# Four later modulation tables moved between the steps of the first layer, with a rounded two-piece spread

**Trace summary.** The page is one execution under the profiler, slowest core; times in us unless marked ns, Lnnn a source line. Parts: engine busy times, 40 slices in busy tenths (PEclk is TensorE's granted clock), DMA queues, the critical chain, the costliest instruction groups (busy, mean ns, idle before and its releaser), DMA issues.

```text
span 248.2 us, 3069 instructions; the slowest of 8 cores (247.1 to 248.2 us)
## 1 busy us (share of the span) xinstructions
PE 238.7 (96%) x1195; PEld 194.0 (78%) x1195; DVE 133.8 (54%) x243; ACT 86.3 (35%) x148; POOL 65.8 (27%) x64
## 2 busy tenths in 40 slices
PE   5979999999999999999999999999999999999992
PEld 4725888628888888877899999888888888888892
DVE  5768343559879932593527423435996273226231
ACT  3204878630011444711048952444301124540000
POOL 5104589903100140045028783060030000000000
PEclk9989999999999999999999999999999999999999
DMA  5999999179940486000130440211000004000211
GB/s 103 286 342 292 287 329 318 69 234 280 202 174 3 182 220 201 3 0 0 31 140 3 169 172 0 95 49 38 0 0 0 3 0 170 0 3 10 77 42 50
DMA packets 11924, 28.38 MB, mean 114 GB/s; under 512 B 1111, under 2 KB 2407, under 8 KB 10880
## 3 DMA queue, kind: packets, MB, share of 16 engines
q1 hardware_dynamic: 11216, 26.81, 34.4%
q0 software_dynamic: 512, 1.12, 2.3%
q10 hardware_dynamic: 176, 0.21, 0.3%
HBM read 22.82 MB, written 5.83 MB: 115 GB/s over the span
## 4 chain that ended last, share of the span: by engine, by line
PE 90%; DMA 5%; DVE 2%; SPq 1%; ACT 1%; issue 0%; DVEq 0%
PE ps_h L954 12%; PE ps_o L962 12%; PE ps_h L955 12%; PE ps_h L956 12%; PE ps_o L964 11%; PE ps_o L963 11%; DMA early<-in_L_cond_ffada_w 5%; PE ps_x L928 2%; PE ps_x L898 2%; PE ps_h L1025 2%; PE ps_o L1041 2%; PE ps_o L1039 2%; PE ps_h L1027 2%; PE ps_h L1026 2%; PE ps_o L1040 2%; DVE xhat L672 1%
## 5 line engine op out<-in xcount | busy, mean ns | idle before, releaser
L591 DVE TENSOR_TENSOR h_lo<-whole,h_hi 128x512 fp32r<-128x512 f32 (+1 forms) x40 | 29.2, 729 | 59.1 <-ACT h_hi L445 56.9
L962 PE MATMUL ps_o<-w_hi,h_hi 128*128 128x512 f32 (+1 forms) x128 | 50.6, 395 | 0.0
L954 PE MATMUL ps_h<-y_hi,w_hi 128*128 128x512 f32 x128 | 50.1, 392 | 0.0
L956 PE MATMUL ps_h<-y_hi,w_lo 128*128 128x512 f32 x128 | 49.8, 389 | 0.0
L955 PE MATMUL ps_h<-y_lo,w_hi 128*128 128x512 f32 x128 | 49.8, 389 | 0.0
L964 PE MATMUL ps_o<-w_hi,h_lo 128*128 128x512 f32 (+1 forms) x128 | 49.1, 384 | 0.0
L963 PE MATMUL ps_o<-w_lo,h_hi 128*128 128x512 f32 (+1 forms) x128 | 49.0, 383 | 0.0
L444 ACT ACTIVATE whole<-ps_h,b_all 128x512 f32<-128x512 f32 (+1 forms) x40 | 26.1, 652 | 57.0 <-PE ps_h L956 47.5
L956 PEld LDWEIGHTS ps_h<-y_hi,w_lo 128*128 128x128 f32 x128 | 24.0, 188 | 5.1
L954 PEld LDWEIGHTS ps_h<-y_hi,w_hi 128*128 128x128 f32 x128 | 24.0, 188 | 5.0
L964 PEld LDWEIGHTS ps_o<-w_hi,h_lo 128*128 128x128 f32 x128 | 24.1, 188 | 4.8
(11 more groups left out here) (143 smaller groups left out, 313.2 us busy)
## 6 DMA issues: line engine op xcount, KB each, us to landing
raw<-in_L_cond_ff_w SPq DMA_DIRECT2D x3, 1024.0 KB, 15.4
x_sb<-in_x SPq DMA_DIRECT2D x3, 1024.0 KB, 6.4
out<-x_sb SPq DMA_DIRECT2D x3, 1024.0 KB, 4.0
early<-in_L_cond_ffada_w SPq DMA_DIRECT2D x4, 512.0 KB, 11.6
raw<-in_L_cond_ada_w SPq DMA_DIRECT2D x2, 1024.0 KB, 11.5
raw<-in_L_cond_ssm_w SPq DMA_DIRECT2D x2, 1024.0 KB, 15.6
raw<-in_L_cond_bwd_w SPq DMA_DIRECT2D x2, 1024.0 KB, 11.8
x_sb<-in_x SPq DMA_DIRECT2D x2, 512.0 KB, 7.2
```

Of the source, the lines that this page charges most:

```text
L591: nc.vector.tensor_tensor(h_lo[:, m, 0:width], whole[:, m % 2, 0:width], h_hi[:, m, 0:width].bitcast(F32), ALU.subtract).then_inc(pipe.h_l ...
L954: nc.tensor.matmul(to, cut_hi, hi, start=(k == 0), stop=False)
L956: last = nc.tensor.matmul(to, cut_lo, hi, start=False, stop=(k == K - 1))
L962: nc.tensor.matmul(to, hi, w2_hi[:, m, part], start=(m == 0), stop=False)
```

**Timings so far.**

- median of 3 runs: 250.64 us (249.89 to 251.83)
- the profiled execution's own time: 249.96 us
- its span, slowest core: 248.2 us (cores: 247.1 to 248.2)
- mean granted TensorE clock of the cores: 0.993 to 1.000
- TensorE matmul busy: 238.7 us (96%)
- VectorE busy: 133.8 us (54%)
- ScalarE busy: 86.3 us (35%)
- GpSimd busy: 65.8 us (27%)
- DMA: 28.38 MB, mean 114 GB/s
- chain that ended last: TensorE 90%, DMA 5%, VectorE 2%
- VectorE `h_lo` piece (L591): x40, mean 729 ns

**Reference program.**

```python
emb = silu(t) @ ada_w + ada_b                     # t: 32 x 512, ada_w: 512 x 1536
shift, scale, gate_msa = split(emb, 3, axis=1)
norm = where(m, layernorm(x) * (1 + scale[:, None]) + shift[:, None], 0)   # x: 32 x 512 x 512
fwd = gelu(norm @ ssm_w1 + ssm_b1) @ ssm_w2 + ssm_b2
bwd = flip(gelu(flip(norm) @ bwd_w1 + bwd_b1) @ bwd_w2 + bwd_b2)
x = x + gate_msa[:, None] * where(m, fwd + bwd, 0)
shift_mlp, scale_mlp, gate_mlp = split(silu(t) @ ffada_w + ffada_b, 3, axis=1)
ff_norm = layernorm(x) * (1 + scale_mlp[:, None]) + shift_mlp[:, None]
h = gelu_tanh(ff_norm @ ff_w1 + ff_b1)            # 512 -> 1024
out = x + gate_mlp[:, None] * (h @ ff_w2 + ff_b2) # 1024 -> 512
```

**Modification.** The strips of the four later tables stand after steps 4, 5 and 6 of layer 1 and after step 0 of layer 2, the spreads after steps 5, 6 and 7 of layer 1 and after step 1 of layer 2. The partial products are cut by VectorE into two fp32r pieces in the rings of the ssm pass, and the spread is two fp32r matmuls. Each bias row is loaded broadcast to all 128 partitions of its table, and VectorE adds the spread result to it. The zeroing of these tables by GpSimd and ScalarE's copies leave.

```diff
@@ sync
-            sp.wait_ge(zeroed, 2)
-            for to, vec in ((gate_b, ffada_b[2 * D:3 * D]), (scale_a, ada_b[D:2 * D]), (shift_a, ada_b[0:D]),
-                            (gate_a, ada_b[2 * D:3 * D])):
-                sp.dma_start(to[0:B, :], to_rows(vec)).then_inc(rows_in, DMA)
...
+            def load_row(i, vec, c):
+                sp.dma_start(tables[i], to_all(vec[D * c:D * c + D])).then_inc(row_in[i], DMA)
             load_third(0, ffada_w, 2)
             sp.wait_ge(b.x_turned, K)
             load_third(1, ada_w, 1)
+            load_row(0, ffada_b, 2)
+            load_row(1, ada_b, 1)
             sp.wait_ge(w1_lo_ready, HALF)
             load_third(2, ada_w, 0)
+            load_row(2, ada_b, 0)
             sp.wait_ge(w1_lo_ready, M)
             load_third(3, ada_w, 2)
+            load_row(3, ada_b, 2)
...
@@ gpsimd
-            nc.gpsimd.memset(table_a[:, 0:3, :], 0.0).then_inc(zeroed, 1)
-            nc.gpsimd.memset(gate_b, 0.0).then_inc(zeroed, 1)
@@ scalar
             cut_hidden(b, 0, b1_b, ACT.Gelu_apprx_tanh, W, cut_weights)
-            for i in range(4):
-                act.wait_ge(mods_done, i + 1)
-                if tables[i] is scale_a:
-                    last = nc.scalar.activation(tables[i], third_banks[i][:, :], ACT.Identity, bias=one[:, 0:1])
-                else:
-                    last = cut(tables[i], third_banks[i][:, :])
-                last.then_inc(tables_ready, 1)
@@ vector
+            dve.wait_ge(spread_ready, K)
+            nc.vector.tensor_copy(spread_r[:, :], spread[:, :]).then_inc(spread_r_ready, 1)
             measure(b, 0, x_tile(0), [x0_in[j // 2] for j in range(J)])
...
+            def cut_parts(i):
+                dve.wait_ge(tok_ready, 1)
+                if i >= RING:
+                    dve.wait_ge(mods_done, i - RING + 1)
+                dve.wait_ge(parts_done, 3 + i)
+                nc.vector.tensor_copy(part_hi[i], third_banks[i][:, :]).then_inc(parts_hi_ready, 1)
+                dve.wait_ge(parts_hi_ready, i + 1)
+                nc.vector.tensor_tensor(part_lo[i], third_banks[i][:, :], part_hi[i].bitcast(F32), ALU.subtract
+                                        ).then_inc(parts_cut, 1)
+            def set_table(i):
+                dve.wait_ge(row_in[i], DMA)
+                dve.wait_ge(mods_done, i + 1)
+                nc.vector.scalar_tensor_tensor(out=tables[i], in0=third_banks[i][:, :],
+                                               scalar=1.0 if tables[i] is scale_a else 0.0, in1=tables[i],
+                                               op0=ALU.add, op1=ALU.add).then_inc(tables_ready, 1)
             def between_0(m):
                 if m == 1:
                     find_4()
+                if m in (4, 5, 6):
+                    if m > 4:
+                        set_table(m - 5)
+                    cut_parts(m - 4)
...
             low_hidden(b, 0, between_0)
-            dve.wait_ge(rows_in, 4 * DMA)
-            dve.wait_ge(b.h_lo_ready, M)
-            for i in range(4):
-                dve.wait_ge(parts_done, 3 + i)
-                if i >= 2:
-                    dve.wait_ge(mods_done, i - 1)
-                add_parts(i, third_banks[i], tables[i])
+            set_table(2)
             dve.wait_ge(x_in[0], DMA)
             measure(b, 1, x_tile(1))
+            cut_parts(3)
             dve.wait_ge(table_b_set, 2)
             scale(b, 1, x_tile(1), xhat, scale_b)
+            set_table(3)
             normal(b, 1, xhat, shift_b)
@@ tensor
             def later_table(i):
-                pe.wait_ge(parts_ready, 3 + i)
-                spread_parts(i, third_banks[i][:, :]).then_inc(mods_done, 1)
-
-            later_strips(0)
-            later_strips(1)
-            pe.wait_ge(tok_ready, 1)
-            later_strips(2)
-            later_table(0)
-            later_strips(3)
-            later_table(1)
-            later_table(2)
-            later_table(3)
+                pe.wait_ge(spread_r_ready, 1)
+                pe.wait_ge(parts_cut, i + 1)
+                nc.tensor.matmul(third_banks[i][:, :], spread_r[:, :], part_hi[i], start=True, stop=False)
+                nc.tensor.matmul(third_banks[i][:, :], spread_r[:, :], part_lo[i], start=False, stop=True
+                                 ).then_inc(mods_done, 1)
+            def modulations(m):
+                find_slots(m)
+                if m == 4:
+                    pe.wait_ge(b.y_lo_ready, K)
+                    later_strips(0)
+                if m == 5:
+                    later_strips(1)
+                    later_table(0)
+                if m == 6:
+                    pe.wait_ge(tok_ready, 1)
+                    later_strips(2)
+                    later_table(1)
+                if m == 7:
+                    later_table(2)
+            layer1(b, 0, modulations)
             pe.wait_ge(tables_ready, 2)
-            def turn_after_tables(k):
-                if k == 0:
-                    pe.wait_ge(tables_ready, 4)
-                turn_chunk(b, 1, k)
-            layer2(b, 0, turn_after_tables, LATE_TURN_AFTER)
+            def table_and_turns(m):
+                if m == 0:
+                    later_strips(3)
+                if m == 1:
+                    later_table(3)
+                if m >= 3:
+                    if m == 3:
+                        pe.wait_ge(tables_ready, 4)
+                    turn_chunk(b, 1, m - 3)
+            layer2(b, 0, table_and_turns, range(M - 1), numbered=False)
             layer1(b, 1)
```

More of the change, by code:

```diff
@@ L84, in build @@
         cond_sb, silu_sb = whole[0:B, 0, :], whole[0:B, 1, :]
-        siluT, spread = sb("siluT", [P, K, B]), sb("spread", [P, P])
+        siluT, spread, spread_r = sb("siluT", [P, K, B]), sb("spread", [P, P]), sb("spread_r", [P, P], F32R)
         ident = sb("ident", [P, P])[:, :]
@@ L114, in build @@
         out_cols = out.rearrange("b s d -> (b s) d").rearrange("(p c) d -> p c d", c=C)
-        mask_in, cond_in, first_rows_in, rows_in, b1_in, b2_in, ff_b2_in = (
-            sem("mask_in"), sem("cond_in"), sem("first_rows_in"), sem("rows_in"), sem("b1_in"), sem("b2_in"), sem("ff_b2_in"))
+        mask_in, cond_in, first_rows_in, b1_in, b2_in, ff_b2_in = (
+            sem("mask_in"), sem("cond_in"), sem("first_rows_in"), sem("b1_in"), sem("b2_in"), sem("ff_b2_in"))
+        row_in = [sem(f"row_in{i}") for i in range(4)]
         x0_in = [sem(f"x0_in{i}") for i in range(2)]
@@ L127, in build @@
         out_stored = [sem(f"out_stored{t}") for t in range(N)]
-        consts_set, zeros_set, ident_ready, first_zeroed, zeroed = (
-            sem("consts_set"), sem("zeros_set"), sem("ident_ready"), sem("first_zeroed"), sem("zeroed"))
+        consts_set, zeros_set, ident_ready, first_zeroed = (
+            sem("consts_set"), sem("zeros_set"), sem("ident_ready"), sem("first_zeroed"))
         silu_done, cond_turned, siluT_ready, b1_turned, b1_ready = (
@@ L149, in build @@
         spread_ready, parts_done, parts_ready = sem("spread_ready"), sem("parts_done"), sem("parts_ready")
+        spread_r_ready, parts_cut, parts_hi_ready = sem("spread_r_ready"), sem("parts_cut"), sem("parts_hi_ready")
         class Pipe:
@@ L223, in build @@
         third_banks = [ps_o[0], ps_o[1], ps_x[0], ps_x[1]]
+        part_hi = [ring_hi[:, i % RING, :] for i in range(4)]
+        part_lo = [ring_lo[:, i % RING, :] for i in range(4)]
         @block.sync
@@ L964, in add_products, with layer2 @@
                 return nc.tensor.matmul(to, lo, w2_hi[:, m, part], start=False, stop=(m == M - 1))
-            def layer2(pipe, s, turn, turn_after=TURN_AFTER):
+            def layer2(pipe, s, turn, turn_after=TURN_AFTER, numbered=True):
                 for m in range(M):
@@ L975, in layer2 @@
                     if m in turn_after:
-                        turn(turn_after.index(m))
+                        turn(turn_after.index(m) if numbered else m)
             def find_slots(m):
@@ L985, in find_slots @@
                     last.then_inc(found_ps, 1)
-            layer1(b, 0, find_slots)
             def later_strips(i):
```

**Forecast.** Taking TensorE as the bound, it cut the block from 8.0 to 6.2 us, saving 1.8 us, less 0.4 us for VectorE's two waits: net 1.4 us saved, giving 249.2 us, between 247.9 and 250.8 us.

**After the run.** The edit cost 4.8% of the run time.

The changed kernel takes 262.09 us (median of 4 runs, 261.22 to 263.25) against 250.29 us for the kernel before (median of 4, 249.89 to 251.83): ratio 1.0477, 95% interval 1.0449 to 1.0505, so 11.8 us slower.

A forecast was written before the change was run, and what follows sets the result against it.

The forecast's parts named there:

- TensorE bounds the kernel; what leaves its queue comes off the end: After the first tile's first layer: TensorE, busy 96% of the span, waits for nothing, so work removed there shortens the kernel.
- The block of 8.0 us becomes 6.2 us, 1.8 us saved: Four later modulations between the first tile's layers: strips 3.5 us, eight spread matmuls 1.8 us, switches 0.8 us replace 8.0 us.
- VectorE's order costs 0.4 us in two waits: Fourth table's cuts end about 0.5 us late; cuts and addition precede the second tile's normalisation; 0.4 us for both waits.
- slack of 2.7 us: Second tile, before the change: normalisation ended at 64.2 us, first turn at 66.92 us; predicted nearly gone with the earlier queue.
- The strongest way to end slower, 253.4 us: Bias broadcasts delay third and fourth weight blocks, TensorE stops in first layer: 4.5 us lost against 1.8 gained; chance 0.06.

**Why the prediction was wrong.**

**The main cause.** The change replaces four bias loads of 64 KB by broadcasts of 256 KB, whose 128 packets all read the same 2 KB of HBM. They come on top of two broadcasts of the same kind that were there (the b2 vectors). They pass slowly: with the DMA engines over 0.9 busy the core moves 74 GB/s at 36 to 40 us and 120 to 137 GB/s at 48 to 56 us, where the kernel before moves 310 GB/s in the first of these. The second tile's load stands behind them and lands at 57 to 65 us instead of 53 to 56 us, and TensorE, which had no wait there, stands still for 10.3 us on the slowest core. With the broadcasts left out and the rest of the change kept, the ratio to the kernel before was 0.997 (0.9936 to 1.0005). With loads of the same size and place from 128 different rows it was 0.9997 (0.9956 to 1.0038). The changed kernel's own 1.048 is from another chip; on the chip of these two, the change with only VectorE's cuts for the fourth table moved ahead of the tile took 1.024 times the kernel before (1.0147 to 1.0324), and 6.6 us more than without the broadcasts. So the broadcasts make the loss inside the spans, and where they read from makes them slow, not the 0.8 MB more. That it is the repeated read, and not the place of the bias vectors in HBM, is likely and not shown.

**A second loss, outside the spans.** The time less the span of the slowest core was 1.8 to 1.9 us in every run of the kernel before and 3.3 to 3.8 us in every run with the new cuts and spreads, with the broadcasts or without; with the broadcasts alone added to the kernel before it stayed at 1.8 to 1.9 us. So 1.6 us of the 11.8 us come from something else in the change. Which part of it is open, and the prediction had no term for it.

**"TensorE bounds the kernel; what leaves its queue comes off the end."** Right as the kernel before stood, and its limit is what was missed: it holds only as long as VectorE and the loads stay ahead. (It did wait there, 0.2 us, inside the block that was to go.)

**"The block of 8.0 us becomes 6.2 us, 1.8 us saved."** The mechanism was right. The insertions took 6.7 us, since strips with their two switches cost 1.2 us and not 0.88 + 0.2 us. So 1.3 us were saved on TensorE. In time the kernel without broadcasts shows 0.3% less, with an interval that just reaches no change: its slowest span is 2.6 us shorter, and about 1.8 us of that go outside the spans. Why the span gains 2.6 us and not 1.3 us isn't assigned.

**"VectorE's order costs 0.4 us in two waits."** This is the step that failed: 10.3 us in its place. It took the second tile as on time, without a reason. Issued 6 us earlier than before, the load took 23.4 us instead of 5.6 us. VectorE's order is not what makes the tile late: with the cuts for the fourth table moved ahead of the tile, a wait of 6.8 us stood at the first turn, and the kernel took 262.25 us where the kernel before took 256.49 us. But it makes the late tile dearer, which the prediction also missed: from the tile's landing to the first turn the four cores where it lands last took 12.1 to 12.8 us in the changed kernel and 9.2 to 9.3 us with the cuts ahead. The step's own sum doesn't close either: of a slack of 2.7 us it took the 1.8 us of the earlier queue, and not the 2.1 us of the two cuts and the addition. That did no harm: without the broadcasts TensorE had no wait at either place, on a chip that grants it a lower clock in these stretches.

**The strongest way to end slower, 253.4 us.** It named the broadcasts, but as 256 KB of ordinary traffic, which delays the weight blocks and stops TensorE inside the first layer. The weight blocks were in time and TensorE did not wait in the first layer. The harm was to what came after them, and more than four times as large (11.8 us, not 2.8 us; the step's own terms, 4.5 less 1.8 us, give 2.7 us). It was given a chance of 0.06.

**What could have been read.** The kernel before has one such broadcast behind other loads, of `ff_b2`, which took 14.3 us on core 5 and landed at 64.1 us. The stretch in which it ends:

```profile
60.00:64.00 4.00, 4.00 (x19) 3.32 (x18) 4.00 (x10) 0.00 (x0) 0.00 (x0) 1.00 0.87 117
```

DMA engines 0.87 busy at 117 GB/s, where the same core moved 255 to 310 GB/s at shares of 0.96 to 1.04, was a sign that four more of these are not priced by their bytes. It was only a sign: the two b2 broadcasts of the same kernel passed in 9.9 and 10.7 us, with 244 GB/s at a share of 0.74 between 40 and 44 us. How many must be under way before they slow down was not tried. The Trainium skill's page "DMA: Bandwidth & Descriptors", in "Latency and other measured facts", tells that copies of equal size ran at 214 or at 103 GB/s by the distance of their rows in HBM alone. No run here varies that distance; that the addresses and not the bytes set the rate is what the run with 128 different rows agrees with.

**The rest of the sum.** From the last matmul before the first insertion (38.3 us before, 39.3 us after, on core 5) to the first turn, the stretch grew from 27.3 us to 38.5 us, by 11.1 us: 10.3 us of waiting and 1.7 us for the clock, less 1.3 us for the block. After the wait TensorE's granted clock was 0.50, its level of 1.2 GHz, and its first eight steps took 73.53 - 69.99 = 3.5 us instead of 8 x 0.23 = 1.8 us. The remaining 0.4 us aren't assigned. Ahead of that stretch core 5 was 1.0 us later than before, in longer waits for the weights of the first two tables (2.6 us against 0.8 us; 1.0 to 2.9 us over the cores against 0.2 to 2.0 us); whether the change makes that or it varies by run is open. Behind it the changed kernel is 0.4 us shorter. The Trainium skill's page "TensorE: Matmul & The Clock Gate", section "Wait — 56ns, not 53.3ns?", gives 427 ns for a step of 512 columns at the low clock and 216 ns at the high one; the trace agrees with the first, 0.43 us, and has 0.23 us for the second.

**What stays open.** Whether the reads collide within one core or between the cores that read their rows at the same time was not tried. Nor is it settled why the same broadcasts cost less with the old order of work: with them alone added to the kernel before it took 259.23 us against 256.49 us, and the tile's load was slow on one core of eight. Holding the tile loads back by some 8 us within the change brought the ratio from 1.046 to 1.032. Whether the later issue did that is open: three of the four cores that gained moved 223 to 358 GB/s between 36 and 40 us, before the held loads could matter. The 1.6 us outside the spans are open too.

**What to carry to other kernels.**

Several loads whose packets each read one small place over and over can cost far more than their bytes (here 65 to 92 GB/s between 36 and 40 us, with the broadcasts, and 303 to 362 GB/s with different rows, on one chip): look up the GB/s and the DMA share of a stretch that already has one before adding more, and put such loads where nothing urgent stands behind them. When work on the bounding engine is made shorter or earlier, price the loads that its neighbours wait for with the same care, since a load issued earlier behind slow ones doesn't land earlier. To tell "too many bytes" from "slow addresses", load the same number of bytes from different rows. Compare the measured time with the slowest core's span too: what a change adds outside the spans is in no trace.

**What was not expected of the hardware.**

- The rate of one core fell to 74 GB/s with its DMA engines 0.90 busy, with four broadcasts of 256 KB under way. With the same loads from different rows the cores moved 303 to 362 GB/s in that stretch.
- The late cores come one of each neighbouring pair. The waits at the fourth spread were 10.1 and 4.2 us on cores 0 and 1, 8.3 and 2.3 on 2 and 3, 2.5 and 10.3 on 4 and 5, 4.0 and 9.1 on 6 and 7. In the second profile of the change the late ones were 1, 2, 5 and 6, so it isn't a fixed core. Between 48 and 56 us core 5 moved 120 and 137 GB/s and an early core, 3, moved more (core 3, as above):

```profile
36.00:40.00 4.00, 4.00 (x21) 2.91 (x23) 1.25 (x2) 3.17 (x7) 3.64 (x3) 1.00 0.72 84
...
48.00:52.00 4.00, 4.00 (x22) 2.66 (x22) 2.56 (x4) 1.27 (x2) 0.13 (x1) 1.00 0.95 261
52.00:56.00 4.00, 4.00 (x21) 2.82 (x23) 1.32 (x3) 1.27 (x2) 1.28 (x1) 1.00 1.02 325
```

  The Trainium skill's "HBM Reference", section "Specifications (TRN2)", says that the two cores of a pair share the bandwidth of their HBM. That one core of each pair comes late fits it, but no run here ran one core of a pair alone.
- In a wait of 10.3 us TensorE's granted clock fell from 1.00 to 0.50, and it was back at 1.00 between 74 and 76 us, after TensorE had taken up work at 70.0 us (core 5 after):

```profile
58.00:61.00 3.00, 1.64 (x8) 1.01 (x6) 0.00 (x0) 0.00 (x0) 0.00 (x0) 1.00 0.95 276
...
64.00:67.00 3.00, 0.00 (x0) 0.00 (x0) 1.69 (x4) 0.00 (x0) 0.00 (x0) 0.50 0.98 262
...
72.00:74.00 2.00, 2.00 (x7) 1.58 (x6) 2.00 (x4) 0.00 (x0) 0.00 (x0) 0.55 0.38 145
74.00:76.00 2.00, 2.00 (x11) 1.63 (x10) 2.00 (x4) 0.00 (x0) 0.00 (x0) 1.00 0.09 35
```
